# Expert rows by 8192 gathers: no fill behind a gather, and each gather waits for the third one ahead of it

## What was changed

The fills go, with their buffer, semaphore and waits. Gathers count one by one on the three semaphores, and each waits until the third gather ahead of it has landed. The last weighing of a stage waits for the last three gathers, where it waited for the last three pairs.

```diff
--- before.py
+++ after.py
@@ -58,7 +58,7 @@
         "table_ready", "v_scored", "weights_ready")
 
 
-FLIGHT = ("indices_ready", "weights_done", "landed0", "landed1", "landed2", "rows_summed", "rows_used", "nudged",
+FLIGHT = ("indices_ready", "weights_done", "landed0", "landed1", "landed2", "rows_summed", "rows_used",
           "layers_read", "stage_done", "stage_open", "loaded")
 SLOTS = 2
 HG = 4
@@ -68,7 +68,7 @@
 STEPS = (6, 18, 30, 42, 52)
 LANES = 3
 FLYING = 3
-assert 2 * (FLYING - 1) <= STEPS[0]
+assert FLYING <= STEPS[0]
 
 
 class Core:
@@ -109,13 +109,12 @@
         self.wt = sb("wt", [P, RING, HP, KP])
         self.merged = sb("merged", [P, 2, T, D])
         self.vkeep = sb("vkeep", [P, D])
-        self.nudge = sb("nudge", [P, 1])
 
     def open(self, block):
 
         self.block, self.stages_done = block, 0
         self.loads = 0
-        self.chosen = self.sums = self.finishes = self.nudges = 0
+        self.chosen = self.sums = self.finishes = 0
         self.read_after = {}
 
     def unique(self, name):
@@ -173,23 +172,17 @@
             pool.wait_ge(s["rows_used"], n - SLOTS + 1)
         for j in range(RG):
             col = RG * part + j
-            pair = (RG * n + j) // 2
-            if j % 2 == 0 and pair >= FLYING:
-                self.landed(pool, pair - FLYING)
+            if RG * n + j >= FLYING:
+                self.landed(pool, RG * n + j - FLYING)
             pool.indirect_dma_start(self.got[slot][:, j, :], None, self.a["L3_ffn_expert_v"],
                                     bass.IndirectOffsetOnAxis(self.expert[:, i, col:col + 1], 0))\
-                .then_inc(s[f"landed{pair % LANES}"], 16)
+                .then_inc(s[f"landed{(RG * n + j) % LANES}"], 16)
             if behind and j in STEPS:
                 self.weigh(pool, n - 1, STEPS.index(j))
-            else:
-                if self.nudges:
-                    pool.wait_ge(s["nudged"], self.nudges)
-                pool.memset(self.nudge[:, :], 0.0).then_inc(s["nudged"], 1)
-                self.nudges += 1
-
-    def landed(self, pool, pair):
-
-        pool.wait_ge(self.sem[f"landed{pair % LANES}"], 32 * (pair // LANES + 1))
+
+    def landed(self, pool, one):
+
+        pool.wait_ge(self.sem[f"landed{one % LANES}"], 16 * (one // LANES + 1))
 
     def weigh(self, pool, n, step, last=False):
 
@@ -202,8 +195,8 @@
             if part == 0:
                 pool.wait_ge(s["weights_done"], i + 1)
             if last:
-                for pair in range(RG * (n + 1) // 2 - FLYING, RG * (n + 1) // 2):
-                    self.landed(pool, pair)
+                for one in range(RG * (n + 1) - FLYING, RG * (n + 1)):
+                    self.landed(pool, one)
             pool.tensor_tensor(rows, rows, self.wt[:, i % RING, HG * part:HG * part + HG, :].rearrange("p h k -> p (h k)")
                                .unsqueeze(2).broadcast_to([P, RG, HD]), ALU.mult).then_inc(s["rows_summed"], 1)
             self.sums += 1
```

## What the kernel has to compute

```python
scores_a = jnp.einsum('bthd,hsd->bths', h, keys_a)   # h = x @ W_in.T in 8 heads of 32
scores_b = jnp.einsum('bthd,hsd->bths', h, keys_b)
...
top_scores, top_pos = jax.lax.top_k(prod_s_flat, K)                        # K = 16
top_expert_idx = jnp.take_along_axis(prod_i_flat, top_pos, axis=-1)
top_weights = jax.nn.softmax(top_scores, axis=-1)
sel_v = expert_v[top_expert_idx]                                           # the gather
activation = jax.nn.sigmoid(jnp.einsum('bthd,d->bth', h, u_shared))[..., None]
weighted_v = jnp.einsum('bthk,bthkd->bthd', top_weights, sel_v)
merged = (activation * weighted_v).reshape(B, T, Dm)
proj = merged @ W_out.T                                                    # then a layer norm
```

## The kernel as it stood

| what | value |
|---|---|
| time, median of three runs | 13121.35 us (13120.56 to 13135.09) |
| span of the profiled execution | 16370.3 us |
| busy: TensorE matmul, VectorE, ScalarE, GpSimd | 5288.3, 6380.6, 2414.5, 9813.4 us |
| the queue of the gathers (q0) | 262144 packets, 134.74 MB, 5.6% of 16 engines |
| GpSimd waits for the first rows of a layer | 4256.4 us, 7 times |

### Its profile

The page is one execution under the profiler, slowest core; times in us unless marked ns, Lnnn a source line. Parts: engine busy times, 40 slices in busy tenths (PEclk is TensorE's granted clock), DMA queues, the critical chain, the costliest instruction groups (busy, mean ns, idle before and its releaser), DMA issues.

```text
span 16370.3 us, 99111 instructions
## 1 busy us (share of the span) xinstructions
PE 5288.3 (32%) x25608; PEld 2602.0 (16%) x25608; DVE 6380.6 (39%) x22280; ACT 2414.5 (15%) x3237; POOL 9813.4 (60%) x16484
## 2 busy tenths in 40 slices
PE   7883032650146103372023600448113350010000
PEld 3342010320123001131011300113002120000000
DVE  4654531454423443164432444225442245205400
ACT  3431011230013001131001300124000120000000
POOL 0003878118873687704887288750688728888887
PEclk8886565775557556586555755668555675555555
DMA  2110020100020002010002001201001200000000
GB/s 34 25 28 8 12 37 12 28 8 16 17 33 7 11 13 39 11 26 11 16 18 32 6 12 19 33 15 21 12 16 22 27 6 12 17 15 12 16 13 13
DMA packets 439186, 296.87 MB, mean 18 GB/s; under 512 B 190700, under 2 KB 400044, under 8 KB 438380
## 3 DMA queue, kind: packets, MB, share of 16 engines
q1 hardware_dynamic: 175032, 154.61, 5.8%
q0 software_dynamic: 262144, 134.74, 5.6%
q10 hardware_dynamic: 1440, 1.18, 0.0%
HBM read 204.96 MB, written 6.72 MB: 13 GB/s over the span
## 4 chain that ended last, share of the span: by engine, by line
DVE 21%; PE 21%; issue 21%; another core or an unknown queue 17%; POOL 15%; ACT 2%; DMA 1%; SPq 0%; ACTq 0%; DVEq 0%; PEldq 0%; POOLq 0%; PEld 0%
POOL got L179 11%; PE ps L1393 4%; PE ps L1376 3%; PE ps L1341 3%; DVE a_part L1495 3%; POOL nudge L187 2%; DVE p_topi L1645 1%; DVE ps L1658 1%; DVE p_topi L1649 1%; DVE p_rest L1642 1%; DVE ps L1660 1%; DVE p_first L1662 1%; PE ps L590 1%; PE ps L477 1%
## 5 line engine op out<-in xcount | busy, mean ns | idle before, releaser
L179 POOL DMA_INDIRECT got<-in_L_ffn_expert_v,expert x8192 | 7848.9, 958 | 6004.3 <-DVE expert L1701 4256.4
L1495 DVE TENSOR_REDUCE a_part<-ps 128x1 f32<-128x512 f32 (+3 forms) x2304 | 1380.2, 640 | 1765.3 <-remote 1141.6
L1442 ACT ACTIVATE a_ex<-ps 128x1024 f32<-128x1024 f32 (+2 forms) x1408 | 1322.8, 965 | 2876.5 <-remote 1783.1
L1341 PE MATMUL ps<-a_ka,a_qa 96*128 96x512 bf16 (+11 forms) x3584 | 1092.1, 388 | 1541.6 <-DVE a_part L1495 623.0
L187 POOL MEMSET nudge<- 128x1 f32 x7612 | 888.6, 117 | 498.7 <-remote 388.0
L1763 PE MATMUL ps<-ident,merged 128*128 128x128 f32 x128 | 34.7, 389 | 3419.0 <-DMA p_lnb<-in_L_ffn_ln_b 1978.5
L1376 PE MATMUL ps<-a_qa,a_ka 99*128 99x512 bf16 (+12 forms) x3584 | 935.1, 358 | 351.4 <-issue 172.6
L1601 PE MATMUL ps<-p_keys,p_hT 32*128 32x256 f32 x1024 | 123.5, 623 | 2648.8 <-ACT p_score L1621 1470.0
L1393 PE MATMUL ps<-a_ex,a_va 128*32 128x512 f32 (+3 forms) x5632 | 804.6, 647 | 73.3 <-ACT a_ex L1442 61.6
L1341 PEld LDWEIGHTS ps<-a_ka,a_qa 96*128 96x128 bf16 (+3 forms) x3584 | 342.6, 106 | 2219.7 <-DVE a_part L1495 959.2
L1630 ACT ACTIVATE wt<-wt 128x128 f32<-128x128 f32 x64 | 19.8, 309 | 4548.3 <-DVE wt L1688 3831.4
(11 more groups left out here) (319 smaller groups left out, 10158.9 us busy)
## 6 DMA issues: line engine op xcount, KB each, us to landing
got<-in_L_ffn_expert_v,expert POOLq DMA_INDIRECT x8192
a_qa<-a_parts SPq DMA_DIRECT2D x288, 128.0 KB
a_ka<-a_parts SPq DMA_DIRECT2D x288, 128.0 KB
e_w<-in_L_ffn_W SPq DMA_DIRECT2D x64, 128.0 KB
e_w<-in_L_ffn_W SPq DMA_DIRECT2D x8, 1024.0 KB
p_wi<-in_L_ffn_W_inT SPq DMA_DIRECT2D x12, 256.0 KB
p_wo<-in_L_ffn_W_outT SPq DMA_DIRECT2D x12, 256.0 KB
x<-in_L_attn_x SPq DMA_DIRECT2D x2, 1024.0 KB
```

The source lines that it names most:

```text
L179: pool.indirect_dma_start(self.got[slot][:, j, :], None, self.a["L3_ffn_expert_v"], bass.IndirectOffsetOnAxis(self.expert[:, i, col:col + ...
L1341: last = pe.matmul(bank[:, c0:c1], qa[0:rows, h, qt * P:(qt + 1) * P], ka[0:rows, h, ch * HALF + c0:ch * HALF + c1], start=True, stop=True)
L1442: act.activation(ex[:, 2 * (n // 2 % 2) + pair, :, 0:width], ps[:, 2 * (n % 2):2 * (n % 2) + 2, 0:width], ACT.Exp, scale=0.25).then_inc(s[ ...
L1495: dve.tensor_reduce(dst, bank, AX.X, ALU.max).then_inc(s["freed"], 1)
```

## On the chip

The edit cost 1.1% of the run time.

The kernel after takes 13261.3 us (median of four runs, 13260.75 to 13275.3) against 13123.13 us in the same job. The ratio is 1.0106, with a 95% interval of 1.0094 to 1.0118: slower by 138 us. Slower was forecast, at 13480 us: a loss of 357 us where 138 us came.

The account below looks back on a forecast made before the run. GpSimd's gathers were taken to set the length of each expert layer. 13121 us, less 440 for removed fills, plus 800 for waits on landings, gave 13480 us, with a range of 12350 to 14300 us.

Parts of the forecast that it names:

- The two parts: Forecast for the GpSimd gathers: 440 us gained from removing fills, and 800 us lost to waits for landings at lower depth.
- GpSimd is on the path, so its time counts nearly in full: All eight expert layers: TensorE's finish idles 3419.0 us before its first transposes, so gather gains or losses count almost in full.
- Half of the fill's 890 us comes back, 440 us: Fills behind GpSimd gathers: removing 7612 of 0.117 us gives 890 us at most; half counted, as gather issue may become exposed.
- Three deep is enough in undisturbed stretches: Gather depth: row sets land about a microsecond after their gather ends, so three gathers, about 3.4 us of cover, suffice.
- Landings have a long tail, and three deep pays for it: Gather waits on GpSimd: cover falls from 6.3 to 3.4 us; some 400 gathers wait 2 us each, 800 us in all.
- The other way out: Landing tail stays short, whole fill comes back, nothing waits: about 12400 us; chance of faster by over 0.2% was 0.40.

## Afterwards

### Why the prediction was right in its direction and wrong in its size

The main cause of the slowdown is the smaller number of gathers in flight: three, where the pairs kept five to six. With the depth and the count of waits changed and the fills kept, the kernel took 1.0137 times the time of the kernel before (1.0120 to 1.0154). The count of waits is not the cause: with six in flight, a wait at each gather and no fills it took 0.9938 (0.9921 to 0.9955). With the fills alone taken away it took 0.9960 (0.9946 to 0.9974). The whole change measured 1.0106. The two parts pull against each other, as forecast, and each was far smaller than forecast.

- **GpSimd is on the path, so its time counts nearly in full: held.** In the kernel after the chain that ended last is GpSimd for 63%, and the transposes of the finish stand idle 5163.5 us. Between the kernel after and one with the old pairs but no fills, the idle time before gathers differs by 182.8 us and the spans by 189.2 us. The row that the prediction read this from did not show it: of its 3419.0 us it put 1978.5 us down to a load.
- **Half of the fill's 890 us comes back, 440 us: failed.** Removing the fills alone saved 55.7 us between medians (13152.63 to 13096.9), which is 7 ns per fill and not the 58 that 440 us needs. The prediction named the reason and did not follow it through: a gather issues under the fill. In the trace of before, the fill of 0.12 us and 0.19 us of idle lay between two gathers; in the kernel after it is 0.30 us of idle, and a quiet gather follows a gather after 1.25 us in both. The traces at three deep agree in size. Gathers, fills and the idle time before them, less the one wait for the first rows, add up to 10720.1 us with the fills (7877.0 + 904.4 + 3.3 + 3369.5 - 1434.1) and 10683.2 us without (7905.4 + 4204.6 - 1426.8), or 5 ns per fill.
- **Three deep is enough in undisturbed stretches: held.** In the kernel after, cut into stretches of 50 us from 1400 us on, 169 have the DMA engines less than a tenth busy. Of their 6006 gathers 98 wait for a landing, 37.4 us in all, hardly more each than the 0.30 us of issue. When the last gather of a stage has ended, the weighing waits 1.6 us for the landing (19.3 us over 12 waits), so rows are there some 2.6 us after a gather's start, within the 3.75 us of three gathers. (The prediction had 3.4 us of cover, at 1.14 us each, as if the whole fill came back.) The Trainium skill, "Perfetto Trace Analysis", section "DMA Instruction — SWDGE (GPSIMD)", says that the end shown for such an instruction is that of writing the descriptors, not of moving the data; the trace agrees, with those 1.6 us behind a gather of 0.95 us.
- **Landings have a long tail, and three deep pays for it: the mechanism held, the term was mis-sized.** 400 gathers at 2 us, 800 us, were forecast. Going from the old pairs to three single gathers cost 1.0137 with the fills and 1.0106 / 0.9960 = 1.0147 without them, 180 to 193 us of 13123. Without fills, the waits for landings rose by 153 (163 to 316) and the idle time before gathers by 182.8 us, 1.2 us for each added wait.
- **Where the size came from.** The prediction gives no count behind the 400. It points to fills that started late, and the view of GpSimd's waits in the trace of before has 397 of them:

```profile
POOL nudge L187 <- remote: 388.0, 397, 3.7
```

By the program a fill waits for the fill ahead of it and for no landing. That execution also ran 3249 us longer than the kernel does. In the kernel that has the same 7612 fills and three gathers in flight, idle time before the fills is 3.3 us in all, and the span is the kernel's time. The late fills were no measure of landings.

- **Net.** Forecast: -440 and +800 us, together 3% slower. Measured: about -55 and +193 us, 1.06% slower. The range held the time; the point was 219 us too high. The sign owes something to luck, as the two errors pulled against each other: with the landings at their measured 193 us and the fills still at 440, the sum would have been 12874 us, faster.
- **The other way out,** a short tail and the whole fill back, at 12400 us, did not come: even the best variant, six gathers in flight and no fills, saved 0.62%. The 12400 does not follow from its own terms either; 890 us off 13121 is 12231.

Where the waits lie can be read from the windows of the kernel after: length, busy time and number of gathers, granted clock, DMA share, GB/s in five stretches of 45 us beside attention.

```profile
1890.00:1935.00 45.00, 10.35 (x10) 0.54 0.96 118
3300.00:3345.00 45.00, 14.78 (x13) 0.80 0.62 90
4560.00:4605.00 45.00, 11.49 (x10) 0.68 1.03 123
6290.00:6335.00 45.00, 10.80 (x10) 0.80 0.68 83
7560.00:7605.00 45.00, 15.12 (x15) 0.57 0.89 120
```

With the DMA engines 62% busy and more, 10 to 15 gathers pass where 36 would at 1.25 us each (the weighing between them takes a little of that). With six in flight, 14 gathers were issued in the first 30 us of the first of these stretches, and 7 with three. A landing that takes about 12 us lets three gathers pass in 12 us when three are in flight. Of the stretches of 50 us, 11 have the DMA engines over half busy; they hold 283 of the 434.6 us of waits for landings. No run took the attention's loads away, so that these loads make the landings late is read from where the waits lie and not shown by a run. Four in flight gave a time equal to the kernel before with its pairs and fills, to within 0.2% (ratio 1.0010).

### What to carry to other kernels

Size the number of transfers in flight by the landing time in the worst stretch, beside the bulk loads of other engines, and not by the quiet one: here 2.6 us became some 12 us in the stretches with the attention's loads, and on the engine that set the end late landings counted nearly in full. Before the time of a small operation between two others is booked as a gain, ask what of the gap stays without it: taking a fill of 0.12 us away saved 5 to 7 ns. And before a term is sized from idle times in a trace, compare the span with the time: the profiled execution that was 25% longer had waits that the kernel does not have.

### What the runs showed of the hardware that was not expected

The start-to-start time of two gathers was 1.25 us with a fill between them and without. No cost of more semaphores or more waits shows: six semaphores with a wait at each gather ran at 0.9938 of the kernel before, and three semaphores with a wait at every second gather and no fills at 0.9960; the two intervals overlap.
